# Layer 1 of a four-layer scan network: from pairs of chunks to four passes over the whole image, with products padded to 128 rows

### What is the reference?

```python
xn = _ln(xh, norm_w, norm_b)                 # over the 192 channels
p = xn @ w_in.T
x1, x2 = (p[..., :C], p[..., C:])
u = x1 @ ssm_in_w.T
xss, z = (u[..., :C], u[..., C:])
z = jax.nn.silu(z)
xss = jax.nn.silu(xss)
xd = jnp.einsum('bhwd,kcd->bhwkc', xss, x_proj_w)      # K = 4 groups of 12 + 8 + 8
dtr = xd[..., :DTRANK]
Bv = xd[..., DTRANK:DTRANK + DSTATE]
Cv = xd[..., DTRANK + DSTATE:]
dt = jax.nn.softplus(jnp.einsum('bhwkr,kdr->bhwkd', dtr, dt_w) + dt_b)
bc = jnp.sum(Bv * Cv, axis=-1)
gain = jnp.sum(bc[..., None] * dt + Ds.reshape(K, C), axis=-2)
y = xss * gain
y = _ln(y, out_norm_w, out_norm_b)
y = y * z
s = y @ ssm_out_w.T
o = s * jax.nn.silu(x2) @ w_out.T
return x + jnp.transpose(o, (0, 3, 1, 2))
```

### Which lines change?

Layer 1 goes over the whole image four times: the first norm of all chunks (written to `ys`), then the three products with Silu of all chunks, then B, C, dt and the sum over the groups of all chunks, then the second norm, the gate, the last two products and the start values of layer 2. `xss`, `z` and `sx2` are kept for the whole image in SBUF. Within a pass the chunks rotate through two to four sets of PSUM banks. The three products to B, C and dt rows become one product to 128 rows (dt at 0, B at 64, C at 96, zeros between); the dt products and the spreads of B*C take all 128 rows, with zero weights where nothing belongs (`bc` is cleared there, and the row of ones comes from a bias of the copy). The weights of layer 1 are loaded during the phase before. The table for Ln and Exp is asked for once a pass. The start values of layer 2 are made chunk by chunk on ScalarE.

```diff
+    extra = cv.take(128, L1X_N)                                  # in layer0_after
...
+                sp.dma_start(extra, t.inp["l1_extra"]).then_inc(G.next_weights, 16)
...
+    xss, z, sx2 = (halves(cv.take(HC, 2 * L), L) for _ in range(3))
+    xc = take_pair(cv, 2, 3)
+    ez = xc
+    term = take_pair(cv, 2, 3)
+    sq, rstd = term[0:2], [term[2][:, m, :] for m in range(2)]
+    bc = [cv.take(128, T) for _ in range(2)]
...
+    conv_bank = lambda j: (6, 0, 2, 4)[j % 4]
+    dt_bank = lambda d: 2 * (d % 2)
+    spread_bank = lambda d: 4 + d % 2
+    rows_bank = lambda i: 6 + i % 2
+    CONVS = (wu[:, :, 0:C], wu[:, :, C:2 * C], wx2)
...
             @block.tensor
...
+                for i in range(NCH):
+                    if i >= 3:
+                        pe.wait_ge(A.ln_std, i - 2)
+                    ln_variance(pe, A, i, bank(3 + i % 3), w["mean"], sq[i % 2])
+                    if i + 2 < NCH:
+                        mean1(i + 2)
+
                 pe.wait_ge(G.wu_ready, 2)
...
+                        if j >= 4:
+                            pe.wait_ge(G.conv_done, j - 3)
+                        conv192(pe, ps, (conv_bank(j), conv_bank(j) + 1), CONVS[m], chunk(ys, i)).then_inc(G.conv_made, 1)
...
-                        for bank, wm in ((0, xb), (1, xcw)):
-                            for h in range(2):
-                                m = pe.matmul(ps[0:K * DS1, 4 * n + bank, :], wm[:, h, :], xss[n][:, h, :],
...
-                                m = pe.matmul(ps[0:HC, 4 * n + 2 + h, :], dtw[:, k, h * HC:(h + 1) * HC], rows_dt[n],
...
-                            pe.matmul(ps[0:HC, 4 * n + k % 2, :], pick[:, k, :], bc[n], start=True, stop=True)\
...
+                        mm = pe.matmul(ps[:, rows_bank(i), :], xr[:, h, :], chunk(xss, i)[:, h, :], start=h == 0, stop=h == 1)
...
+                        mm = pe.matmul(bank(dt_bank(d) + h), dtw[:, k, h * HC:(h + 1) * HC], rows[i % 2],
+                                       start=True, stop=True)
...
+                    if d >= 2:
+                        pe.wait_ge(G.term_done, 2 * (d - 1))
+                    pe.matmul(bank(spread_bank(d)), pick[:, k, :], bc[i % 2], start=True, stop=True).then_inc(G.bc_spread, 1)
...
+                for i in range(NCH):
+                    dt_of(i, 0)
+                    dt_of(i, 1)
+                    if i + 1 < NCH:
+                        project(i + 1)
+                    spread(i, 0)
+                    dt_of(i, 2)
+                    spread(i, 1)
+                    dt_of(i, 3)
+                    spread(i, 2)
+                    spread(i, 3)
...
+                for i in range(NCH):
+                    if i + 2 < NCH:
+                        mean2(i + 2)
+                    if i + 1 < NCH:
+                        variance2(i + 1)
+                    pe.wait_ge(G.yz_done, i + 1)
+                    pe.wait_ge(G.s_done, i)
+                    conv192(pe, ps, (0, 1), so, chunk(z, i)).then_inc(G.out_made, 1)
+                    if i:
+                        last_conv(i - 1)
...
             @block.scalar
...
+                for i in range(NCH):
+                    if i + 1 < NCH:
+                        square(A, i + 1)
+                    root(A, i, 3 + i % 3)
+                    if i:
+                        ln_bias(act, A, i - 1, xc[(i - 1) % 3], w["b"], chunk(ys, i - 1))
...
+                    act.activation(rows[i % 2], ps[:, rows_bank(i), :], ACT.Identity, bias=one_at).then_inc(G.rows_copied, 1)
...
+                def scan_start(i):
+                    act.wait_ge(G.x_done, i + 1)
+                    for h in range(2):
+                        act.activation(chunk(ys, i)[:, h, :], chunk(xs, i)[:, h, :], ACT.Identity, scale=dsum2[:, h:h + 1])\
+                           .then_inc(G.init_done, 1)
...
             @block.vector
...
+                def centre1(i):
+                    if i >= 3:
+                        v.wait_ge(A.ln_out, i - 2)
+                    ln_centre(v, A, i, bank(i % 3), chunk(xs, i), xc[i % 3])
...
-                for h in range(2):
-                    v.tensor_scalar(ys[:, h, :], xs[:, h, :], dsum2[:, h:h + 1], None, ALU.mult).then_inc(G.init_done, 1)
...
+    extra = np.zeros((128, L1X_N), f)
+    extra[0:K * DTR1 + 1, 0:K * C] = dtw.reshape(K * DTR1 + 1, -1)
+    extra[64:64 + K * DS1, K * C:K * (C + HC)] = pick.reshape(K * DS1, -1)
```

More of the change, by code:

```diff
@@ L168, in ln_square, with ln_root @@
     act.activation(sq, xc, ACT.Square).then_inc(S.ln_square, 1)
-def ln_root(act, S, r, banks, rstd, eps):
-    act.preload_act_table_set("natural_log_exp_and_others")
+def ln_root(act, S, r, banks, rstd, eps, load=True):
+    if load:
+        act.preload_act_table_set("natural_log_exp_and_others")
     for n in range(len(S)):
@@ L797, in layer0_after @@
     with ExitStack() as stack:
-        G = semaphores(nc, stack, "weights image mean_done hid_made hid_done att_made att_done added")
+        G = semaphores(nc, stack, "weights next_weights image mean_done hid_made hid_done att_made att_done added")
         S = semaphore_pair(nc, stack, LN_SEMS + " gate_loaded gated part_done", ways=QUAD)
@@ L890, in layer1 @@
     cv = Carver(t.arena)
-    wt = cv.take(HC, L1_N)
+    wt, extra = cv.take(HC, L1_N), cv.take(128, L1X_N)
     w = {n: wt[:, a:e] for n, (a, e) in L1_W.items()}
     half2 = lambda n: w[n].rearrange("p (h o) -> p h o", h=2)
[L894 to L898, removed]
@@ L899, in layer1 @@
-    wu = cv.take(HC, 4 * C).rearrange("p (h o) -> p h o", h=2)
-    xc, sq, xn, xss, z, sx2, ez, rz, gain, term = (take_pair(cv, 2) for _ in range(10))
-    rstd = take_pair(cv, 1)
+    win, ssmin, wx2, so, wo, xr, dd = (half2(n) for n in ("win", "ssmin", "wx2", "so", "wo", "xr", "D"))
+    dtw = extra[:, 0:K * C].rearrange("p (k c) -> p k c", k=K)
+    pick = extra[:, K * C:K * C + K * HC].rearrange("p (k c) -> p k c", k=K)
+    AT = K * (C + HC)
+    one_at, ddp = extra[:, AT:AT + 1], extra[0:HC, AT + 1:AT + 1 + 2 * K]
@@ L902, in layer1 @@
+    rows = [t.arena[:, m * T:(m + 1) * T] for m in range(2)]
+    wu = cv.take(HC, 4 * C).rearrange("p (h o) -> p h o", h=2)
+    xss, z, sx2 = (halves(cv.take(HC, 2 * L), L) for _ in range(3))
[4 more added lines that the diff above has]
+    bc = [cv.take(128, T) for _ in range(2)]
     dsum, dsum2 = cv.take(HC, 2), cv.take(HC, 2)
-    ddp = cv.take(HC, 2 * K)
-    rows_b, bc = ([cv.take(K * DS1, T) for _ in range(2)] for _ in range(2))
@@ L905, in layer1 @@
-    rows_dt = [cv.take(K * DTR1 + 1, T) for _ in range(2)]
     xs, ys, ps = halves(t.xs[0:HC, :], L), halves(t.ys[0:HC, :], L), t.ps
[L907 to L919, removed]
-    with ExitStack() as stack:
[L922 to L926, removed]
-        with nc.Block() as block:
[L928 to L933, removed]
+    bank = lambda n: ps[0:HC, n, :]
@@ new lines, in layer1 @@
+    two = lambda n: ps[0:HC, n:n + 2, :]
+    conv_bank = lambda j: (6, 0, 2, 4)[j % 4]
[3 more added lines that the diff above has]
+    CONVS = (wu[:, :, 0:C], wu[:, :, C:2 * C], wx2)
+    with ExitStack() as stack:
+        G = semaphores(nc, stack, "wu_made wu_ready dsum_done dsum2_done init_done conv_made conv_done "
+                       "rows_made rows_copied bc_cleared bc_done dt_z dt_done bc_spread term_done gain_done y_done "
+                       "yz_done out_made s_done o_made x_done")
+        A, M = semaphore_pair(nc, stack, LN_SEMS, "ln")
+        with nc.Block() as block:
@@ L935, in _, with mean1 @@
             @block.tensor
             def _(pe):
-                pe.wait_ge(G.weights, 64)
+                def mean1(i):
+                    if i >= 3:
+                        pe.wait_ge(A.ln_centered, i - 2)
+                    ln_mean(pe, A, bank(i % 3), w["mean"], chunk(xs, i))
+                mean1(0)
+                mean1(1)
                 for h in range(2):
                     for m in range(2):
-                        mm = pe.matmul(ps[0:HC, h, 0:2 * C], win[:, m, h * HC:(h + 1) * HC], ssmin[:, m, :],
+                        mm = pe.matmul(ps[0:HC, 6 + h, 0:2 * C], win[:, m, h * HC:(h + 1) * HC], ssmin[:, m, :],
@@ L942, in _ @@
                                        start=m == 0, stop=m == 1)
                     mm.then_inc(G.wu_made, 1)
-                pe.wait_ge(G.wu_ready, 2)
[L946 to L970, removed]
-                        for bank, wm in ((0, xb), (1, xcw)):
-                            for h in range(2):
-                                m = pe.matmul(ps[0:K * DS1, 4 * n + bank, :], wm[:, h, :], xss[n][:, h, :],
-                                              start=h == 0, stop=h == 1)
-                        m.then_inc(S[n].rows_made, 1)
-                        pe.wait_ge(S[n].sx2_done, r + 1)
-                        for h in range(2):
[L978 to L987, removed]
-                                m = pe.matmul(ps[0:HC, 4 * n + 2 + h, :], dtw[:, k, h * HC:(h + 1) * HC], rows_dt[n],
[L989 to L995, removed]
```

(242 more changed lines are left out.)

99 lines of the change are left out of this document (7 added, 92 removed).

### Where does the old version spend its time?

One profiled execution on the slowest core, in us unless ns is written; L12 is line 12 of the kernel. 1 busy time (PEld: TensorE's weight loads), 2 busy tenths in 40 slices (PEclk: granted clock), 3 DMA queues, 4 the chain that ended last, 5 costly groups with the idle time before them and its releaser, 6 DMA issues. The chain is left out here.

```text
span 30601.5 us, 155505 instructions
## 1 busy us (share of the span) xinstructions
PE 21580.9 (71%) x40992; PEld 5586.5 (18%) x40992; DVE 22758.1 (74%) x11912; ACT 14270.9 (47%) x17217; POOL 20768.1 (68%) x5013
## 2 busy tenths in 40 slices
PE   7778477784777847778477784777847778477784
PEld 1121111211112111121111211112111121111211
DVE  8849688496884968849688496884968849688496
ACT  5535255352553525535255352553525535255352
POOL 7939379393793937939379393793937939379393
PEclk8879689796887968879688796887968879688796
DMA  4525345253452534525345253452534525345253
GB/s 116 126 49 138 75 116 126 49 138 75 116 126 49 138 75 116 126 49 138 75 116 126 49 139 75 116 125 48 138 75 116 126 49 138 75 116 126 49 139 75
DMA packets 1063979, 3083.26 MB, mean 101 GB/s; under 512 B 326904, under 2 KB 345496, under 8 KB 1053872
## 3 DMA queue, kind: packets, MB, share of 16 engines
q1 hardware_dynamic: 1063088, 3073.31, 43.0%
HBM read 1280.32 MB, written 165.22 MB: 47 GB/s over the span
## 5 line engine op out<-in xcount | busy, mean ns | idle before, releaser
L725 DVE TENSOR_TENSOR_SCAN arena<-ps,arena 128x1024 f32<-128x1024 f32 x6144 | 13932.6, 2317 | 572.3 <-ACT ps L651 233.9
L565 PE MATMUL ps<-arena,scan_consts 128*32 128x512 f32 x24576 | 11894.2, 646 | 3053.9 <-POOL arena L762 3051.4
L762 POOL TENSOR_TENSOR arena<-arena 128x2048 f32<-128x2048 f32 x3072 | 13824.2, 4529 | 0.0
L651 ACT ACTIVATE ps<-arena 128x1024 f32<-128x1024 f32 x6144 | 6797.5, 1108 | 5481.9 <-DVE arena L725 5468.6
L708 DVE TENSOR_TENSOR arena<-ps,arena 128x2048 f32<-128x2048 f32 x2048 | 4678.7, 2285 | 1249.0 <-ACT ps L636 1238.3
L565 PEld LDWEIGHTS ps<-arena,scan_consts 128*32 128x32 f32 x24576 | 2601.6, 117 | 12667.5 <-issue 7550.1
L754 POOL TENSOR_TENSOR arena<-arena 128x2048 f32<-128x2048 f32 x1024 | 4638.2, 4529 | 315.3 <-DMA arena<-arena 253.4
L549 PE MATMUL ps<-xs,arena 96*128 96x512 f32 (+1 forms) x4096 | 2816.8, 838 | 320.3 <-DVE arena L708 287.9
L742 POOL TENSOR_TENSOR arena<-arena,xs 96x1024 f32<-96x1024 f32 x512 | 1338.5, 2616 | 2087.6 <-ACT arena L621 2087.6
L1029 POOL TENSOR_TENSOR arena<-arena 96x1024 f32<-96x1024 f32 x192 | 445.6, 2340 | 3081.8 <-DVE arena L1120 3081.8
L636 ACT ACTIVATE ps<-arena 128x1024 f32<-128x1024 f32 x2048 | 2081.1, 1016 | 449.8 <-DMA arena<-arena 393.8
(11 more groups left out here) (116 smaller groups left out, 12584.8 us busy)
## 6 DMA issues: line engine op xcount, KB each, us to landing
arena<-arena SPq DMA_DIRECT2D x3072, 512.0 KB, 9.0
arena<-rows_scratch SPq DMA_DIRECT2D x2048, 512.0 KB, 5.1
rows_scratch<-arena SPq DMA_DIRECT2D x256, 128.0 KB, 6.3
gate_scratch<-arena SPq DMA_DIRECT2D x64, 384.0 KB, 3.4
arena<-gate_scratch SPq DMA_DIRECT2D x64, 384.0 KB, 5.5
xs<-x_in SPq DMA_DIRECT2D x8, 3072.0 KB, 23.5
out<-arena SPq DMA_DIRECT2D x64, 384.0 KB, 3.0
fold_scratch<-arena SPq DMA_DIRECT2D x8, 2916.0 KB, 16.6
```

The lines of the kernel that those rows point to most:

```text
L565: mm = pe.matmul(ps[32 * q:32 * q + 32, YBANK + half, :], state_sum, ring[:, P % RING, u, half * T:(half + 1) * T], start=False, stop=r == ...
L651: act.activation(decay_bank(U), dt_rep[:, dt_slot[g], :], ACT.Exp, scale=neg_a[:, col:col + 1])\
L725: v.tensor_tensor_scan(state, flip(decay_bank(U), k), state, 0.0 if first else carry[:, p, u:u + 1], ALU.mult, ALU.add).then_inc(S.h_made, 1)
L762: pool.tensor_tensor(ring[:, P % RING], ring[:, P % RING], c_rep[:, 2 * n:2 * n + 2, :], ALU.mult)\
```

### How fast was the old version?

| what | value |
| --- | --- |
| time, median of 3 runs | 30617.96 us (30607.63 to 30619.18) |
| profiled execution, its own time | 30603.25 us |
| its span | 30601.5 us |
| PE, DVE, ACT, POOL busy in the span | 71%, 74%, 47%, 68% |
| stretch of layer 1 in the first image, from the end of the last DVE operation of layer 0 to the end of its own last one | 1539.25 to 2024.17 us |
| PE, DVE, ACT, POOL busy in 1548 to 2045 us | 425.73, 141.89, 147.44, 55.69 us |
| TensorE's granted clock in 1548 to 2045 us | 0.76 |

### What did the forecast say?

TensorE was taken to set the pace in layer 1. The passes sum to about 340 us an image where it took 485, so 145 us less, 1160 us over eight, giving 29,450 us, range 29,230 to 29,850 us.

### Did it help?

The edit saved 4.2% of the run time.

| what | value |
| --- | --- |
| time after, median of 4 runs | 29322.06 us (29312.06 to 29327.25) |
| time before beside it, median of 4 runs | 30612.79 us |
| ratio | 0.9578, 95% interval 0.9563 to 0.9592 |
| profiled execution after, its own time and its span | 29327.25 and 29325.3 us |
| layer 1 of the first image after | 1538.99 to 1867.53 us, 328.5 us (before 484.9) |

What follows compares the result with a forecast made beforehand.

Steps and rivals of the forecast that it cites:

- That few rows, not waits, set the clock: Layer 1's dt and spread stage: products from 49 and 32 rows bring the granted clock to 0.50 though TensorE stays busy.
- That zero rows count: Padded matmuls of layer 1: zero rows might not lift the clock; then 88 us more an image, about 30,150 us.
- The sum of the passes: Layer 1 after the change: all passes and the hand-over together about 340 us an image, 145 us less than before.
- first norm, with the start: First pass of layer 1: centring, square, root and bias in a loop of about 5 us a chunk; 50 us.
- three products: Second pass of layer 1: 24 products of 3.43 us, 83 us, 85 with the rise of the clock.
- B, C, dt and the sum over groups: Third pass of layer 1: 14 matmuls a chunk, 12 us at full clock, 96 us, and 5 to start.
- hand-over to the second norm: Between third and fourth pass: a chain through GpSimd, VectorE and ScalarE with TensorE idle, 15 us.
- second norm, gate, last products: Fourth pass of layer 1: 12 matmuls a chunk, 82 us, and 5 to warm up and drain.
- The first norm's loop of about 5 us a chunk, put down to three rotating buffers: First pass of layer 1: a chunk takes about 5 us since only three buffers rotate.
- The weight load in the phase before: Layer 1's weight load, moved to the phase before: part of the 145 us saved an image, not sized separately.
- The way to end slower: Layer 1: clock stays low and new passes stall on rotating buffers by 70 us an image; 30,720 us; slower 0.03.

### Why the forecast of 29,450 us held, and which of its terms were mis-sized

The main cause of the gain, and the largest part of it, is the clock. Before, the products of dt (49 rows) and the spreads of B*C (32 rows) ran for the most part at a granted clock of 0.50, the 1.2 GHz level, although TensorE was busy. With zero weights up to 128 rows they run at 1.00. They took 151.7 us of TensorE's time an image before (38.4, 38.7, 37.3 and 37.4 for the four pairs) and take 82.5 us after (the third pass without its B, C and dt rows): 69 of the 158.9 us that an image loses between layer 0 and layer 2. TensorE's idle time fell by 44 us, and the one product to the B, C and dt rows takes 14 us where the three of before took 43. The other 16 us are spread over the remaining products.

That the padding is behind the clock is shown from both sides: with the padding undone and the four passes kept, the kernel takes 0.9829 of the time before (the change: 0.9578), and TensorE is busy for all of a 153.80 us stretch at clock 0.50; with the padding alone, in the old pairs of chunks, it takes 0.9833 at clock 0.98 in that stage. So each part alone is worth 1.7%, the padding and all that is not padding (the passes, with the single product and the earlier load of the weights). The last 0.8% comes only with both: in the old pairs the first dt products of a pair and the product to the B, C and dt rows still ran at nearly full clock, in an unbroken pass without padding they fall to half as well, so the padding saves 105 us an image there and 65 us in the pairs.

- **That few rows, not waits, set the clock.** This step held. It was read from a stretch of 36 us in which the clock was 0.50 while TensorE was busy for 32.22 us. The page "TensorE: Matmul & The Clock Gate" of the Trainium skill, section "What's actually happening", says that the clock follows how busy TensorE has been; if that means time at work, the 153.80 us of unbroken work at 0.50 differ from it, and the measurement decides. How many products with few rows it takes stays open: with dt alone at 49 rows the padded pass went to and fro between 1.00 and 0.50 (mean 0.78), with the spreads alone at 32 rows it stayed at 1.00.
- **That zero rows count.** The forecast left open that they might not, and priced that at 88 us an image, 30,150 us. They count: the padded pass runs at 1.00. The added rows have zero weights; their data are not zero in the dt products (they hold the B and C rows) and zero in the spreads. The spreads' rows of zeros count too: with only the spreads padded, in one run, the pass has a mean clock of 0.78 and takes 133.3 us, with neither padded 0.51 and 202.7. Without padding the pass takes 105 us an image more than with it, not 88, for the most part because the product to the B, C and dt rows (96 rows) falls to half clock as well (3.71 us for 1.72), being between the others.
- **The sum of the passes.** It gave 340 us an image (the terms add up to 338); layer 1 takes 328.5.

| term | forecast, us | measured, us |
| --- | --- | --- |
| first norm, with the start | 50 | 49.3 (1538.99 to 1588.32) |
| three products | 85 | 83.5 (to 1671.81) |
| B, C, dt and the sum over groups | 101 | 97.2 (to 1769.05) |
| hand-over to the second norm | 15 | 20.2 (to 1789.23) |
| second norm, gate, last products | 87 | 78.3 (to 1867.53) |

The steps that failed in size are the last two and the third. The fourth pass was summed as 12 matmuls for each of 8 chunks, but ten of these (the means of the first three chunks and the variances of the first two, 20 records) had already run in the hand-over: 10 x 0.86 = 8.6 us were counted twice, nearly all of the 8.7 us. The hand-over was forecast with TensorE idle; TensorE was busy for 11.69 of its 20.20 us, and the term was short by 5 us. Its chain in the timeline of the changed kernel:

```profile
1769.05 3.60 PE L140 MATMUL ps<-ys,arena 96*96 96x512 f32 x8
...
1774.07 1.99 POOL L1212 TENSOR_TENSOR ys<-ys,arena 96x1024 f32<-96x1024 f32 x1 [1.82 <-DVE arena L1150]
1776.10 1.41 DVE L1156 SCALAR_TENSOR_TENSOR ys<-ys,arena 96x512 f32<-96x512 f32 x2 [2.10 <-POOL ys L1212]
1777.43 2.47 DVE L155 TENSOR_TENSOR arena<-ys,ps 96x512 f32<-96x512 f32 x4
1778.82 1.06 ACT L169 ACTIVATE arena<-arena 96x1024 f32<-96x1024 f32 x1 [10.26 <-DVE arena L155]
...
1780.02 3.70 PE L148 MATMUL ps<-arena 96*96 96x512 f32 x4 [7.37 <-ACT arena L169]
...
1783.51 2.66 PE L140 MATMUL ps<-ys,arena 96*96 96x512 f32 x4
1783.76 0.68 ACT L178 ACTIVATE arena<-ps,eps 96x512 f32<-96x512 f32 x1 [2.58 <-PE ps L148]
...
1785.14 1.41 DVE L163 SCALAR_TENSOR_TENSOR arena<-arena 96x512 f32<-96x512 f32 x2 [5.24 <-ACT arena L181]
...
1786.10 1.96 PE L148 MATMUL ps<-arena 96*96 96x512 f32 x4
1786.58 1.34 ACT L187 ACTIVATE arena<-arena 96x512 f32<-96x512 f32 x2 [0.54 <-DVE arena L163]
1787.95 1.22 DVE L1178 TENSOR_TENSOR arena<-arena 96x1024 f32<-96x1024 f32 x1 [1.40 <-ACT arena L187]
```

Each engine in turn waits for the one before it, from GpSimd's last sum to the gate, and after an idle 7.37 us TensorE's product for the variance takes 3.70 us where 1.88 is its time at full clock. The engines of the chain were named rightly. The forecast priced it as a whole, so which links it had too low is not known; the slow variance product is 1.8 of the 5 us, and 5.0 us pass before GpSimd's last sum begins (1769.05 to 1774.07). The third pass needed 97 us with its start, not 101. For the second pass, 24 products of 3.43 us are 82.3 us, which the forecast wrote as 83. The hand-over came out 5 us longer and the other terms together 15 us shorter than forecast, so the sum is nearer than its terms partly by luck.

- **The first norm's loop of about 5 us a chunk, put down to three rotating buffers.** The size held: a chunk's scaling starts every 5.03 us (1560.80, 1565.84, 1570.86). The reason did not. The loop runs from the scaling at 1560.80 to the next centring at 1562.13 on VectorE, then to a square at 1563.51 and the two steps of the root at 1564.47 and 1565.17 on ScalarE, and back to the scaling at 1565.84. The bias, which frees the buffer that this centring needs, had ended at 1561.99, and a centring that needs no freed buffer also starts 1.33 us after the scaling before it (1555.77 to 1557.10). So the order of the operations on the two engines sets the 5 us, and the forecast met them by luck; more buffers were not tried.
- **Not in the sum.** The gap between layer 1's end and layer 2's first product fell from 11.35 to 8.81 us. What shortened it was not tried.
- **The weight load in the phase before.** TensorE's first product comes 4.3 us after layer 0's last operation where it came 12.1 us after: 7.7 us an image.
- **The way to end slower** (half clock and 70 us of stalls) did not occur in either half: the clock was 1.00, and in the third pass TensorE was idle for 0.87 us of 97.2.

With B, C and dt rows from three products again, two of which ran side by side, all else as changed, the kernel takes 0.9624 of the time before: against these the single product is worth 18 us an image, and the loss shows that the third pass has no slack.

### What carries over to other kernels?

Where TensorE is busy and the granted clock is still 0.50, look at the rows of its products: filling their weights with zeros to 128 rows cost TensorE no time here and gave the clock back. Restructuring so that an engine never waits and making that engine faster are worth more together than apart, so measure both alone before dropping either. When terms of a sum meet at a hand-over, check that no work is counted on both sides of it.

### What did the runs show of the hardware that was not expected?

- The clock at half with an engine that never pauses: 153.80 us busy of 153.80 us at 0.50, with products from 49, 32 and, one in seven, 96 rows. With the dt products from 49 rows and the spreads from 128, the same order of products ran at 1.00 in one part of the pass and at 0.50 in another; what tips it was not tried.
- A change between products from 128 and from 32 rows cost about 0.16 us (1.02 for 0.86 us from a spread to the next product), with the clock at 1.00. The page "TensorEngine Tiling (Array Packing)" of the Trainium skill, section "Key Properties", says that a change of the tiling mode drains the engine; the added time fits that, though no row shows the drain itself.
- Two products of 32 columns at different places of the array ran side by side: twelve records took 3.71 us where twelve one after the other would take 5.15. The same section says that different tiles can work in parallel; the trace agrees, with loads of weights coming in pairs.
